# A graph layer's tail: two half layers staggered, and work exchanged between ScalarE and VectorE

### What is the reference?

```python
def _cxin_conv(x, a, eps, W, b):
    ax = a @ x                                # a: 4096 x 4096, x: 4096 x 128, float32
    h = ax + (1.0 + eps[0]) * ax
    for i in range(3):
        h = jax.nn.relu(h @ W[i].T + b[i])    # W: 3 x 128 x 128
    return h
out1 = _cxin_conv(x, adj, eps1, W1, b1)
out2 = _cxin_conv(x2, adj, eps2, W2, b2)
merged = jnp.concatenate((out1, out2), axis=1) @ Wm.T + bm
return _layernorm(x + merged, axis=-1)
```

### What was edited?

The first branch's half layers, which ran as pairs, are staggered: layer (0, 0) comes two products earlier, layer (0, 1) after the deferred products, and row tiles of the second branch stand between the halves of layers 1 and 2. The merges of a row tile are written one behind the other. ScalarE takes over the scaling of the second branch, and the ReLU of layer 1's second half; VectorE takes over two roundings and other row tiles. ScalarE writes the high part ahead of the full one in layers 0 and 1. A half layer's first two matmuls wait for the high part alone, the third for the low part. Where an instruction has several waits, their order is changed. The diff, cut:

```diff
@@ SyncE
-            for t in range(HT):
+            for t in reversed(range(HT)):
                 sp.wait_ge(end_out_ready[t], 1)
@@ ScalarE
+            act.wait_ge(ax_done[0], 1)
             act.wait_ge(two_eps_ready, 1)
-            act.wait_ge(ax_done[0], 1)
             scale_first(0)
             scale_first(1)
-            round_h(0)
-            relu(0)
             relu_hi(0)
-            round_h(1)
-            relu(1)
+            relu(0, 0)
+            scale_second(0)
+            scale_second(1)
             relu_hi(1)
             row_tile_relu(0, 0)
-            row_tile_relu(2, 0)
+            row_tile_relu(3, 0)
+            relu(0, 1)
+            relu(1, 1)
+            row_tile_relu(0, 1)
             round_h(2)
-            row_tile_relu(0, 1)
-            row_tile_relu(1, 1)
-            relu(2)
-            row_tile_relu(0, 2)
-            row_tile_relu(2, 2)
+            relu(0, 2)
+            row_tile_relu(1, 2)
+            row_tile_relu(3, 2)
@@ ScalarE, new function
+            def scale_second(half):
+
+                act.wait_ge(ax_done[1], 1)
+                nc.scalar.activation(g[:, half * HT:(half + 1) * HT, :], ps_ax[1][:, half * HW:(half + 1) * HW], ACT.Copy,
+                                     scale=two_eps[:, 1:2]).then_inc(g_scaled, 1)
@@ VectorE, new function
+            def round_h(half, l):
+
+                dve.wait_ge(h_ready[half], l + 1)
+                nc.vector.tensor_copy(h_hi[:, half, :], h[:, half, :]).then_inc(h_hi_ready[half], 1)
@@ VectorE
-            dve.wait_ge(h_ready[0], 1)
-            nc.vector.tensor_copy(h_hi[:, 0, :], h[:, 0, :]).then_inc(h_hi_ready[0], 1)
+            round_h(0, 0)
             h_low(0, 0)
+            round_h(1, 0)
+            centre_merge(0)
             h_low(1, 0)
-            centre_merge()
+            h_low(0, 1)
+            centre_merge(1)
             relu(0)
-            h_low(0, 1)
+            round_h(1, 1)
             h_low(1, 1)
-            dve.wait_ge(ax_done[1], 1)
-            scale_second(0)
-            scale_second(1)
-            relu(1)
             row_tile_relu(1, 0)
-            row_tile_relu(3, 0)
+            row_tile_relu(2, 0)
             h_low(0, 2)
+            row_tile_relu(2, 1)
+            row_tile_relu(1, 1)
             h_low(1, 2)
-            row_tile_relu(2, 1)
+            row_tile_relu(0, 2)
+            centred_to_psum(3)
             row_tile_relu(3, 1)
+            row_tile_relu(2, 2)
             relu(2)
-            row_tile_relu(1, 2)
-            centred_to_psum(3)
             dve.wait_ge(x_cen_ready, 1)
             sum_rows(0)
             sum_rows(1)
-            row_tile_relu(3, 2)
@@ TensorE, the half layer
+                cols, dst = weight_cols(0, l), ps_z[half][:, 0:HW]
+                if l > 0:
+                    pe.wait_ge(h_ready[half], l + 1)
+                pe.wait_ge(h_hi_ready[half], l + 1)
                 if l == 0:
                     pe.wait_ge(w_lo_ready, 1)
-                pe.wait_ge(h_lo_ready[half], l + 1)
-                cols, dst = weight_cols(0, l), ps_z[half][:, 0:HW]
                 nc.tensor.matmul(dst, w_hi[:, cols], h_hi[:, half, :], start=True, stop=False)
                 nc.tensor.matmul(dst, w_lo[:, cols], h_hi[:, half, :], start=False, stop=False)
+                pe.wait_ge(h_lo_ready[half], l + 1)
                 nc.tensor.matmul(dst, w_hi[:, cols], h_lo[:, half, :], start=False, stop=True).then_inc(z_done[half], 1)
@@ TensorE, the order
-            for t in range(TILES - DEFER, TILES - 2):
+
+            for t in range(TILES - DEFER, TILES - 3):
                 tile_products(t, (1,))
+            product(hi, hi, 1, TILES - 3)
             layer(0, 0)
-            layer(0, 1)
+            product(lo, hi, 1, TILES - 3)
+            product(hi, lo, 1, TILES - 3)
             tile_products(TILES - 2, (1,))
             tile_products(TILES - 1, (1,), stop=True).then_inc(ax_done[1], 1)
+            layer(0, 1)
             layer(1, 0)
+            for q in (1, 0, 3, 2):
+                row_tile_layer(q, 0)
             layer(1, 1)
-            for l in range(LAYERS - 1):
-                for q in range(CT):
-                    row_tile_layer(q, l)
+            for q in range(CT):
+                row_tile_layer(q, 1)
             layer(2, 0)
+            for q in (0, 2, 1):
+                row_tile_layer(q, 2)
             layer(2, 1)
-            row_tile_layer(0, 2)
-            row_tile_layer(1, 2)
             for t in (0, 1):
                 merge_first(t)
-            for t in (0, 1):
                 merge_second(t)
-            row_tile_layer(2, 2)
             row_tile_layer(3, 2)
             for t in (2, 3):
                 merge_first(t)
-            for t in (2, 3):
                 merge_second(t)
```

More of the change, by code:

```diff
@@ L231, in scale_first, with relu @@
                                      scale=two_eps[:, 0:1]).then_inc(h_ready[half], 1)
-            def relu(l):
-                act.wait_ge(z_done[0], l + 1)
-                nc.scalar.activation(h[:, 0, :], ps_z[0][:, 0:HW], ACT.Relu, bias=bias(0, l)).then_inc(h_ready[0], 1)
+            def relu(half, l):
+                act.wait_ge(z_done[half], l + 1)
+                nc.scalar.activation(h[:, half, :], ps_z[half][:, 0:HW], ACT.Relu,
+                                     bias=bias(0, l)).then_inc(h_ready[half], 1)
             def relu_hi(l):
@@ L288, in _ @@
                                  accum_out=end_mean[:, 2:3]).then_inc(square_done[3], 1)
-            for t in range(HT, CT):
+            for t in reversed(range(HT, CT)):
                 act.wait_ge(square_done[t], 1)
@@ L319, in weights_low @@
             def weights_low():
+                dve.wait_ge(w_hi_ready, 1)
                 dve.wait_ge(layers_landed[0], 16)
-                dve.wait_ge(w_hi_ready, 1)
                 nc.vector.tensor_tensor(w_lo[:], par[:, branch_cols(0)], w_hi[:].bitcast(F32),
                                         ALU.subtract).then_inc(w_lo_ready, 1)
+            def round_h(half, l):
+                dve.wait_ge(h_ready[half], l + 1)
+                nc.vector.tensor_copy(h_hi[:, half, :], h[:, half, :]).then_inc(h_hi_ready[half], 1)
             def h_low(half, l):
-                dve.wait_ge(h_ready[half], l + 1)
+                if half == 0:
+                    dve.wait_ge(h_ready[half], l + 1)
                 dve.wait_ge(h_hi_ready[half], l + 1)
+                if half == 1:
+                    dve.wait_ge(h_ready[half], l + 1)
                 nc.vector.tensor_tensor(h_lo[:, half, :], h[:, half, :], h_hi[:, half, :].bitcast(F32),
@@ L337, in relu @@
                                         ALU.add, ALU.max).then_inc(h_ready[1], 1)
-            def scale_second(half):
-                nc.vector.tensor_scalar(g[:, half * HT:(half + 1) * HT, :], ps_ax[1][:, half * HW:(half + 1) * HW],
-                                        two_eps[:, 1:2], None, ALU.mult).then_inc(g_scaled, 1)
             def row_tile_relu(q, l):
@@ L357, in merge_means, with centre_merge @@
                     nc.vector.bn_aggr(x_mean[:, b, :], x_stats[:, b, :]).then_inc(wm_mean_done, 1)
[L359 to L364, removed]
+            def centre_merge(b):
+                dve.wait_ge(wm_mean_done, b + 1)
+                nc.vector.tensor_scalar(wm_cen[:, b, :], merge_w(b), x_mean[:, b, 0:1], None,
+                                        ALU.subtract).then_inc(wm_cen_ready, 1)
             def x_stat(t):
@@ L384, in sum_rows @@
             def sum_rows(t):
-                for i in range(HT):
+                for i in reversed(range(HT)):
                     dve.wait_ge(m_done[i], 1)
@@ L465, in tile_products @@
             def tile_products(t, branches, stop=False):
+                pe.wait_ge(hi_ready, t)
                 if t < X_ON_DVE:
@@ L469, in tile_products @@
                     pe.wait_ge(first_cols_ready, t)
-                pe.wait_ge(hi_ready, t)
                 for b in branches:
@@ L493, in row_tile_layer @@
                 if l == 0:
+                    pe.wait_ge(g_scaled, q // HT + 1)
                     pe.wait_ge(layers_landed[1], 16)
-                    pe.wait_ge(g_scaled, q // HT + 1)
                 else:
@@ L501, in merge_first @@
             def merge_first(t):
+                pe.wait_ge(h_ready[t // HT], LAYERS + 1)
                 pe.wait_ge(wm_cen_ready, 2)
-                pe.wait_ge(h_ready[t // HT], LAYERS + 1)
                 if t >= HT:
```

### What did one profiled run look like?

One profiled execution on the slowest core, in us unless ns is written; L12 is line 12 of the kernel. 1 busy time (PEld: TensorE's weight loads), 2 busy tenths in 40 slices (PEclk: granted clock), 3 DMA queues, 4 the chain that ended last, 5 costly groups with the idle time before them and its releaser, 6 DMA issues.

```text
span 62.2 us, 845 instructions; the slowest of 8 cores (61.5 to 62.2 us)
## 1 busy us (share of the span) xinstructions
PE 55.5 (89%) x255; PEld 43.1 (69%) x255; DVE 47.1 (76%) x117; ACT 35.7 (57%) x81; POOL 7.3 (12%) x17
## 2 busy tenths in 40 slices
PE   5959499998999999999999999999999999999600
PEld 1304165666888888888888888888888888999400
DVE  0000596969999999789999995969989669886840
ACT  5400333324696854688896894879780754963730
POOL 1001553513500530000005000000000000000000
PEclk9999999999999999999999999999999999999999
DMA  0597999989999999999999999999610000000022
GB/s 0 160 314 124 306 334 251 259 326 338 306 363 368 330 304 269 302 350 302 330 332 348 316 316 314 310 326 307 234 56 0 0 0 0 11 0 0 0 79 90
DMA packets 5620, 13.49 MB, mean 217 GB/s; under 512 B 624, under 2 KB 1520, under 8 KB 5616
## 3 DMA queue, kind: packets, MB, share of 16 engines
q1 hardware_dynamic: 5616, 13.44, 69.1%
HBM read 13.18 MB, written 0.26 MB: 216 GB/s over the span
## 4 chain that ended last, share of the span: by engine, by line
PE 71%; DMA 17%; SPq 3%; DVE 2%; ACT 1%; issue 1%
PE ps_ax L463 60%; DMA raw<-in_full 17%; SPq L160 3%; PE ps_g L498 3%; PE ps_z L487 1%; PE ps_ax L498 1%; PE ps_z L489 1%; PE ps_z L488 1%; PE ps_z L509 1%; ACT hi L221 1%; DVE y_out L449 1%; PE ps_z L515 1%; ACT y_out L294 1%; DVE end_stats L441 1%; PE ps_m L515 0%
## 5 line engine op out<-in xcount | busy, mean ns | idle before, releaser
L221 ACT ACTIVATE hi<-raw 128x512 fp32r<-128x512 f32 (+1 forms) x31 | 18.5, 596 | 10.3 <-DMA raw<-in_full 10.3
L316 DVE TENSOR_TENSOR lo<-raw,hi 128x512 fp32r<-128x512 f32 x31 | 23.1, 745 | 0.7
L463 PE MATMUL ps_ax<-hi 128*128 128x512 f32 x62 | 20.3, 396 | 1.5 <-ACT hi L221 1.5
L463 PE MATMUL ps_ax<-hi,lo 128*128 128x512 f32 x62 | 20.0, 390 | 0.0
L463 PE MATMUL ps_ax<-lo,hi 128*128 128x512 f32 x62 | 20.0, 390 | 0.0
L463 PEld LDWEIGHTS ps_ax<-hi 128*128 128x128 f32 x62 | 11.2, 188 | 5.6 <-DVE hi L306 3.4
L310 DVE TENSOR_TENSOR lo<-raw,hi 128x256 fp32r<-128x256 f32 x31 | 13.0, 420 | 1.8 <-ACT hi L219 1.5
L219 ACT ACTIVATE hi<-raw 128x256 fp32r<-128x256 f32 x24 | 10.0, 419 | 7.4 <-DMA raw<-in_full 6.6
L463 PEld LDWEIGHTS ps_ax<-lo,hi 128*128 128x128 f32 x62 | 11.6, 188 | 2.6
L463 PEld LDWEIGHTS ps_ax<-hi,lo 128*128 128x128 f32 x62 | 11.6, 188 | 2.4
L306 DVE CAST hi<-raw 128x256 fp32r<-128x256 f32 x7 | 2.2, 319 | 7.1 <-DMA raw<-in_full 7.1
(11 more groups left out here) (65 smaller groups left out, 37.6 us busy)
## 6 DMA issues: line engine op xcount, KB each, us to landing
raw<-in_full SPq DMA_DIRECT2D x31, 384.0 KB, 10.6
par<-in_params SPq DMA_DIRECT2D x2, 192.0 KB, 9.4
raw<-in_first SPq DMA_DIRECT2D x1, 256.0 KB, 8.4
out<-y_out SPq DMA_DIRECT2D x2, 128.0 KB, 1.8
raw<-in_second SPq DMA_DIRECT2D x1, 128.0 KB, 9.5
par<-in_params SPq DMA_DIRECT2D x1, 128.0 KB, 8.8
par<-in_params SPq DMA_DIRECT2D x1, 68.0 KB, 11.1
```

The costliest lines, as they stand in the source:

```text
L221: nc.scalar.activation(hi[:, s, cols], raw[:, r, cols], ACT.Copy).then_inc(hi_ready, 1)
L316: nc.vector.tensor_tensor(lo[:, s, A0:], raw[:, r, A0:], hi[:, s, A0:].bitcast(F32), ALU.subtract).then_inc(lo_ready, 1)
L463: return nc.tensor.matmul(ps_ax[b][:], x_part[:, s, x], adj_part[:, s, A0:], start=False, stop=stop)
```

### What were the times without the change?

| | before |
|---|---|
| median of 3 runs | 64.19 us (64.04 to 64.33) |
| the profiled execution's own time | 63.98 us |
| its span, slowest core | 62.2 us |
| TensorE matmul busy | 55.5 us (89%) |
| TensorE weight load busy | 43.1 us (69%) |
| VectorE busy | 47.1 us (76%) |
| ScalarE busy | 35.7 us (57%) |
| GpSimd busy | 7.3 us (12%) |

### What did the forecast say?

The prediction took TensorE to bound the last stretch: 0.3 to 0.4 us saved there, 0.1 us given back in new holes, so 64.19 less 0.3 is 63.9 us, between 63.5 and 64.4 (0.46 faster, 0.37 within 0.5%, 0.17 slower).

### Faster or slower?

Run time went down by 0.52%.

The kernel takes 63.92 us with the change (median of 22 runs, 63.65 to 64.49), against 64.27 us before (22 runs). The ratio is 0.9948, with a 95% interval of 0.9927 to 0.9969: faster by half a per cent.

What follows compares the result with a forecast made beforehand.

Steps and rivals of the forecast that it cites:

- TensorE is the bound in the last stretch: From the second branch's first deferred product to the last merge matmul, TensorE binds, not waits: 10.0 us matmuls in 10.3 us.
- the size of its holes: Small holes between TensorE's matmuls in the last stretch: about 0.3 us that reordering can win back, perhaps a little more.
- The reordering closes the holes: In the staggered layers, the new order hides rounding and subtraction behind row tiles; reordering can win back about 0.3 us.
- The end keeps its steps and is held back 0.1 us by ScalarE's queue: After the matmuls, square, root, reciprocal and scaling stay, move with TensorE's end, and are held back about 0.1 us.
- VectorE's late ReLU just arrives: Second half's last ReLU, after four row-tile-sized VectorE instructions starting about 0.27 us apart, arrives just as TensorE wants it.
- the feared case: VectorE's late ReLU and row tiles take 0.35 us each; TensorE stands some 0.5 us before merges; 64.6 us (slower: 0.17).
- The TensorE term: The saving at TensorE from closing small holes in the last stretch: 0.3 to 0.4 us.
- the 0.1 us given back in new holes: The sum's deduction from the saving at TensorE: 0.1 us lost again in new holes that the change opens.

### Why the time was forecast well and its cause only in part

**The main cause.** The kernel got faster because the new order of the work, together with half layers that start before their low part is ready, closed holes on TensorE, and because the latest of several waits is now written first. The stretch from TensorE's last product of the first branch to ScalarE's last scaling was 11.97 us before and 11.58 us after, 0.39 us shorter. The new order and the new division of the work together with the split wait (a half layer's first two matmuls wait for the high part alone) brought it to 11.74 us, 0.23 us shorter; the order of the waits took the other 0.16 us. It is not the new order of the work by itself: with the new order and the new division alone, all waits left as before, the kernel took 64.64 us against 64.28 us, slower by 0.56% (interval 0.22% to 0.90%), and the stretch was 12.24 us. The parts can't be added up one by one. The two changes of the waits without the new order of work brought the stretch to 11.74 us too, so the new order is worth 0.16 us on top of both, and only where the split wait is there. Writing the late wait first is the steadiest part: it was worth 0.16 us in the kernel before, 0.13 us with the split wait, 0.27 us with the new order and 0.16 us as the last step to the whole change.

**TensorE is the bound in the last stretch: right; the size of its holes: wrong.** The prediction counted 10.0 us of matmuls in 10.3 us and took the 0.3 us between them as what a reordering could win. TensorE's rates didn't change (0.227 us a product, 0.22 us a row-tile matmul), and TensorE's part of the stretch fell from 10.94 to 10.61 us, 0.33 us, against the 0.3 to 0.4 us that the prediction summed. But its 10.3 us end where the chain leaves TensorE, at 58.25 us, behind the seventh of the eight merge matmuls, and its 10.0 us count all eight:

```profile
57.96 0.29 PE ps_m L515 x2
58.25 0.02 issue
```

With seven the count is 9.74 us, so the holes were about 0.56 us. Counted on all eight cores, as what the matmuls' starts take beyond their packed steps (0.227 us a product, 0.118 us a half layer's matmul, 0.112 us each of a row-tile matmul's two passes), they are 0.56 us before too, 0.23 us after, and 0.81 us with the new order of work alone. That the gain of 0.33 us met the forecast is in part luck: the prediction took the whole of a count that was too small, and the change won somewhat more than half of the real holes.

**The reordering closes the holes: this step failed.** The prediction said that reordering could win back 0.3 us and that the new order hides rounding and subtraction behind row tiles. The reordering alone opened more than it closed: TensorE's part grew from 10.94 to 11.18 us. Layer (0, 0) now comes two products earlier, and layer (0, 1) behind the deferred products, with only layer (1, 0) and four row-tile matmuls between it and layer (1, 1), which takes its output. The low parts were not ready, and TensorE stood: from the third matmul of layer (1, 0) to that of layer (1, 1) took 1.70 us, against 1.36 us with the whole change. With the split wait put into that kernel (the first two matmuls run while the low part is computed) the kernel took 64.57 us against 64.90 us, faster by 0.37% (interval 0.12% to 0.63%); with the order of the waits put into it instead, it took 65.03 us, slower than before by 0.18% (interval 0.01% faster to 0.38% slower). The prediction didn't name the split wait, though the diff shows it, and gave what it does to the new order.

**The order of the waits: missing from the prediction.** It had no term for it, and it is 0.16 us of the 0.39. The trace of before had a sign of it. ScalarE's last root, which has two waits with the late one written second, starts 0.10 us after the square that it waits for (58.89 to 58.99), and the reciprocal behind it, which has one wait, 0.04 us after the root (59.28 to 59.32). ScalarE's first scaling starts 0.49 us after TensorE's last first-branch product where the late wait is written second, and 0.43 us where it is written first; the scaling of the second branch in the kernel after, whose waits are on one semaphore alone, starts 0.43 us after its product (51.27 to 51.70). So a wait that is met long before costs 0.05 to 0.06 us when it is written ahead of the late one, and nothing that these rows show when it is written behind it. The Trainium skill, Perfetto Trace Analysis, section Identifying Dependency Chains, says that an instruction which waits on several engines may have "EventSemaphore instructions inserted prior to the instruction with additional wait conditions". The traces agree and show which wait is moved: the one that is written second stands in an EVENT_SEMAPHORE record of its own, the one that is written first on the instruction. In the kernel before, that record for the last product starts at 47.99 us, and the scaling 0.06 us behind it, at 48.05 us; with the late wait first, no record stands between them.

The head start of one instruction is not yet a gain of the kernel. In the old order of work the earlier first scaling moved no matmul, because TensorE had deferred products to run. With the order of the waits alone the kernel became 0.42% faster (64.00 us against 64.28 us, interval 0.14% to 0.71%) and the stretch 0.16 us shorter, through layer (1, 1), whose second matmul came 0.07 us earlier, through the merges, which gained about 0.04 us more, and through the last matmul and the end, 0.05 us together.

**The end keeps its steps and is held back 0.1 us by ScalarE's queue: the steps right, the delay wrong.** From TensorE's end to the last scaling it took 1.03 us before and 0.96 us after. The new order of work alone lengthened it to 1.06 us, 0.03 us instead of the forecast 0.1. The order of the waits alone shortened it to 1.00 us: the root starts 0.04 us after the last square instead of 0.10 us, but VectorE's queue then holds the reciprocal, so that less than half of it arrives. With both it is 0.96 us.

**VectorE's late ReLU just arrives: right.** VectorE's instructions ahead of it start 0.26 us apart, the last ReLU ends at 56.84 us, TensorE's weight load for it starts at 56.89 us and the matmul at 56.98 us, 0.22 us after the one ahead. Over the eight cores its second pass comes 0.01 us late. So there was no room left: had the instructions ahead run 0.35 us each, as in the feared case, TensorE would have stood.

**The sum.** The forecast was 63.9 us, the median is 63.92 us. That the two agree so closely is partly luck. The TensorE term was of the right size, but from a count of holes that was too small and for a cause that alone makes the kernel slower; the 0.1 us given back in new holes didn't come; and the price of the waits' order, which is 0.16 us of the 0.39, had no term.

**What stays open.** The split wait's share depends on the order of work: 0.10 us in the old order and 0.50 us in the new (12.24 to 11.74), both without the order of the waits. How the division between ScalarE and VectorE and TensorE's order share the 0.16 us that both bring on top was not tried. Restoring the old third layer and merges in the kernel after made the stretch 12.17 us, longer than before, and the new third layer and merges in the kernel before were not tried, so these parts have no price of their own. Each stretch is from one profiled execution, and with both changes of the waits in the old order of work the time, 64.82 us against 64.87 us, doesn't tell a gain from none (ratio 0.9937 to 1.0022).

### What carries over to other kernels?

Where an engine is full but for small holes, count its work at its own rates, let the work and the stretch end at the same instruction, and take the difference as the most that any new order can bring: 0.56 us here, of which 0.33 us was won. Then ask of each moved piece which of its inputs comes last, and let the parts that don't need it run first. Write the latest of several waits first: here it brought the waiting instruction 0.05 to 0.06 us forward, which shortened the kernel where nothing else held the next step. When the parts of a change are tested, test them in combination, and by a stretch of the trace that agrees between undisturbed cores as well as by the time.

### What did the runs show of the hardware that was not expected?

The place of a wait in the program has a price: 0.49 against 0.43 us from the last product to the scaling, 0.10 against 0.04 us from the square to the root, with the same instructions and the same semaphores. The wait that is written first rides on the instruction, the second is a record of its own, and where that one is the late one, the instruction starts 0.06 us behind the record.

The stretch agrees between cores far better than the time between runs: on seven cores of eight it is 11.95 to 11.97 us before, while whole runs of that kernel differ by 0.8 us (64.03 to 64.84). The cores that stand apart do so at its very beginning. On two cores of the kernel after it is 11.69 and 11.71 us, and on both of them the product behind the last one of the first branch starts 0.33 to 0.34 us after it, where 0.23 us is the rule; from there on they run much like the others. The same holds for the one core of the kernel before that stands apart (12.09 us, 0.34 us).
